# Shifted scores interleaved over four row tiles, one read of the scores by ScalarE, and a moved output projection in an attention block

## What was changed

Five edits. TensorE computes the shifted scores of both halves b in one go: the terms of maxima and masks first, then the products with b and j innermost, so that four consecutive matmuls use row tiles at partitions 0, 32, 64 and 96 and write four banks; before, b was the outer loop and two row tiles alternated. The output projection moves from between the two halves of the plain scores to ahead of both. ScalarE reads each half of the scores once (`probs`, exponential, with the new semaphore `exp_read`, which the plain scores now wait for), and makes `probs_high` from `probs` in SBUF with a copy (`exp_done` as before). Both exponentials stand ahead of both copies, and the layer norms of even steps follow the copies. On VectorE the tokens and statistics of group i+3 (even steps) and `parity_keys` (odd steps) move ahead of `low_attention`, with a matching swap on GpSimd.

```diff
@@ -476,22 +476,24 @@
                 pe.wait_ge(q_low_ready, g + 1)
                 pair, p = q // 2, q % 2
                 products = [(k_high[pair], q_high[pair]), (k_high[pair], q_low[pair]), (k_low[pair], q_high[pair])]
-                for b in range(2):
-                    for s in range(4):
+                for s in range(4):
+                    for b in range(2):
                         at = (b * 4 + s) * ROWS
                         for j in range(2):
                             tile = slice(TILE * j, TILE * (j + 1))
                             pe.matmul(scores[b][:, j, s * ROWS:(s + 1) * ROWS],
                                       aux_keys_wide[tile, at:at + WIDE], aux_bf[tile, :],
                                       start=(s == 0), stop=False, skip_group_check=True)
-                    for half in range(HALVES):
-                        for k, (ks, qs) in enumerate(products):
+                for half in range(HALVES):
+                    for k, (ks, qs) in enumerate(products):
+                        for b in range(2):
                             for j in range(2):
                                 r = 32 * (2 * b + j)
                                 mm = pe.matmul(heads_of(b, j, half, n),
                                                ks[r:r + 32, half, p, 0:n], qs[r:r + 32, p, half, :, :],
                                                start=False, stop=(half == 1 and k == 2), skip_group_check=True)
-                    mm.then_inc(shifted_done, 1)
+                            if half == 1 and k == 2:
+                                mm.then_inc(shifted_done, 1)
 
             def output_projection(g):
                 n = rows_of(g)
@@ -512,11 +514,11 @@
                 pe.wait_ge(q_plain_ready, g + 1)
                 pe.wait_ge(k_parity_ready, g + 1)
                 for b in range(2):
-                    if b == 1 and runs(g, -2):
+                    if b == 0 and runs(g, -2):
                         output_projection(g - 2)
                     if b == 1 and isinstance(g, int) and g == 1:
                         keep_busy(bank[1], AWAIT_EXP)
-                    wait(pe, exp_done, 2 * g - 1 + b)
+                    wait(pe, exp_read, 2 * g - 1 + b)
                     for j in range(2):
                         tile = slice(TILE * j, TILE * (j + 1))
                         pe.matmul(scores[b][0:n, j, 0:4 * ROWS], plain_queries[tile, 0:n],
@@ -721,21 +723,22 @@
                 act.activation(attn_high[:, :, 0:n], bank[0][:, 0:224].rearrange("p (c t) -> p c t", c=2)[:, :, 0:n],
                                ACT.Copy).then_inc(t2_copied, 1)
 
-            def exponentials(g):
-
+            def exponentials(g, b):
+
+                n = rows_of(g)
+                act.wait_ge(shifted_done, 2 * g + 1 + b)
+                wait(act, probs_low_ready, 2 * g - 1 + b)
+                act.activation(probs[0:n, b * 8:(b + 1) * 8, 0:n].rearrange("p (j s) t -> p j s t", j=2),
+                               scores[b][0:n, :, 0:4 * ROWS].rearrange("p j (s t) -> p j s t", s=4)[:, :, :, 0:n],
+                               ACT.Exp).then_inc(exp_read, 1)
+
+            def round_probs(g, b):
                 n = rows_of(g)
                 if isinstance(g, int) and g == 0:
                     act.wait_ge(probs_zeroed, 4)
-                for b in range(2):
-                    act.wait_ge(shifted_done, 2 * g + 1 + b)
-                    wait(act, probs_low_ready, 2 * g - 1 + b)
-                    wait(act, pv_done, 2 * g - 1 + b)
-                    for dst in (probs[0:n, b * 8:(b + 1) * 8, :], slots_of(probs_high, b, n)):
-                        ins = act.activation(dst[:, :, 0:n].rearrange("p (j s) t -> p j s t", j=2),
-                                             scores[b][0:n, :, 0:4 * ROWS].rearrange("p j (s t) -> p j s t", s=4)[:, :, :, 0:n], ACT.Exp)
-                    ins.then_inc(exp_done, 1)
-                    if g % 2 == 0 and g + 2 + b < GROUPS:
-                        layernorm(g + 2 + b, b)
+                act.wait_ge(exp_read, 2 * g + 1 + b)
+                wait(act, pv_done, 2 * g - 1 + b)
+                act.activation(slots_of(probs_high, b, n), probs[0:n, b * 8:(b + 1) * 8, 0:n], ACT.Copy).then_inc(exp_done, 1)
 
             def step(i, q):
                 p = q % 2
@@ -765,7 +768,20 @@
                 if p == 1 and runs(i, 1):
                     scale_queries(i + 1)
                 if runs(i, 0):
-                    exponentials(i)
+                    if p == 0:
+                        exponentials(i, 0)
+                        exponentials(i, 1)
+                        round_probs(i, 0)
+                        if runs(i, 2):
+                            layernorm(i + 2, 0)
+                        round_probs(i, 1)
+                        if runs(i, 3):
+                            layernorm(i + 3, 1)
+                    else:
+                        exponentials(i, 0)
+                        exponentials(i, 1)
+                        round_probs(i, 0)
+                        round_probs(i, 1)
                 if runs(i, 1):
                     round_values(i + 1, 1 - p)
                 if p == 0 and runs(i, 2):
@@ -923,11 +939,11 @@
                 if p == 0 and runs(i, 2):
                     inverse_deviation(i + 2, 0, aggr_done, eps_added, rstd_ready)
                     layernorm_shift(i + 2, 0)
-                if p == 0 and runs(i, -2):
-                    inverse_deviation(i - 2, SECOND, aggr2_done, eps2_added, rstd2_ready)
                 if p == 0 and runs(i, 3):
                     inverse_deviation(i + 3, 1, aggr_done, eps_added, rstd_ready)
                     layernorm_shift(i + 3, 1)
+                if p == 0 and runs(i, -2):
+                    inverse_deviation(i - 2, SECOND, aggr2_done, eps2_added, rstd2_ready)
                 if p == 1 and runs(i, 4) and i + 4 > 1:
                     low_patches(i + 4, p)
                 if p == 1 and runs(i, -2):
@@ -1106,13 +1122,13 @@
                         low_max(i)
                     if runs(i, 2):
                         token_statistics(i + 2)
-                    if runs(i, -2):
-                        second_statistics(i - 2)
-                    if runs(i, -1):
-                        low_attention(i - 1)
                     if runs(i, 3):
                         tokens(i + 3)
                         token_statistics(i + 3)
+                    if runs(i, -1):
+                        low_attention(i - 1)
+                    if runs(i, -2):
+                        second_statistics(i - 2)
                     if runs(i, -2):
                         second_layernorm(i - 2)
                 else:
@@ -1126,12 +1142,12 @@
                         divide(i - 1)
                     if runs(i, 0):
                         low_max(i)
+                    if runs(i, 1):
+                        parity_keys(i + 1)
                     if runs(i, -1):
                         low_attention(i - 1)
                     if runs(i, -2):
                         second_statistics(i - 2)
-                    if runs(i, 1):
-                        parity_keys(i + 1)
                     if runs(i, -2):
                         second_layernorm(i - 2)
                     if runs(i, 1):
```

More of the change, by code:

```diff
@@ L216, in vit_block @@
             sem(n) for n in ("t1_done", "q_done", "k_done", "v_done", "q_copied", "k_copied", "v_copied")]
-        scores_done, max_ready, mt_done, shift_high, shift_ready, shifted_done, exp_done = [
-            sem(n) for n in ("scores_done", "max_ready", "mt_done", "shift_high", "shift_ready", "shifted_done", "exp_done")]
+        scores_done, max_ready, mt_done, shift_high, shift_ready, shifted_done, exp_read, exp_done = [
+            sem(n) for n in ("scores_done", "max_ready", "mt_done", "shift_high", "shift_ready", "shifted_done", "exp_read", "exp_done")]
         pv_done, sum_inverted, attn_ready, t2_done, t2_copied, proj_done, h2_added = [
```

## The program it belongs to

```python
h = concat([cls_tok, patches(x) @ W.T + b + pos])            # 64 x 37 x 256
n = layernorm(h)
q, k, v = (heads(n @ W.T) * 256**-0.5 for W in (W_query, W_key, W_value))
scores = where(causal, q @ k.T * 16**-0.5, -inf)
weight = softmax(scores, axis=-1)
h = h + heads_back(weight @ v) @ W_proj * 256**-0.5
h = h + fp8_linear(layernorm(h))                             # one scale over all of it
```

## Where the time went without the edit

| | before |
|---|---|
| median of three runs | 316.35 us |
| the profiled execution's own time | 316.63 us |
| its span | 314.5 us |
| TensorE (matmul) busy | 278.4 us, 89% |
| VectorE busy | 242.8 us, 77% |
| GpSimd busy | 198.0 us, 63% |
| ScalarE busy | 185.4 us, 59% |
| granted TensorE clock, 60 to 264 us | 1.00 |
| wait of TensorE and its weight loads for `probs_high` at the plain scores, 60 to 264 us | 5.7 + 4.0 us |

### Its profile

The page is one execution under the profiler, slowest core; times in us unless marked ns, Lnnn a source line. Parts: engine busy times, 40 slices in busy tenths (PEclk is TensorE's granted clock), DMA queues, the critical chain, the costliest instruction groups (busy, mean ns, idle before and its releaser), DMA issues.

```text
span 314.5 us, 8115 instructions
## 1 busy us (share of the span) xinstructions
PE 278.4 (89%) x3095; PEld 222.9 (71%) x3095; DVE 242.8 (77%) x590; ACT 185.4 (59%) x326; POOL 198.0 (63%) x264
## 2 busy tenths in 40 slices
PE   7689999999999999999999999999999999436773
PEld 4568688779778778787887897797787767324442
DVE  3348677879888889788888888797887866667882
ACT  4337764773684575576557647736834752079972
POOL 4444967977976976986887779779666765100000
PEclk9799999999999999999999999999999999955555
DMA  7702030030020020110200300300000000002332
GB/s 241 229 19 87 0 91 3 2 89 0 2 90 2 6 83 3 46 45 2 75 16 0 90 2 1 89 2 2 3 1 2 2 0 2 1 3 58 87 89 77
DMA packets 8068, 12.91 MB, mean 41 GB/s; under 512 B 1600, under 2 KB 4318, under 8 KB 8030
## 3 DMA queue, kind: packets, MB, share of 16 engines
q1 hardware_dynamic: 8030, 12.39, 13.8%
HBM read 9.97 MB, written 2.42 MB: 39 GB/s over the span
## 4 chain that ended last, share of the span: by engine, by line
PE 37%; ACT 24%; issue 21%; DVE 4%; ACTq 0%; POOL 0%; POOLq 0%; DVEq 0%
PE bank L376 13%; ACT probs_high L734 6%; ACT probs L734 5%; PE scores L522 4%; PE bank L505 3%; PE scores L491 3%; PE bank L413 3%; PE scores L527 3%; ACT ln L675 2%; ACT ln_high L688 2%; ACT x_high L669 2%; ACT q_full L700 2%; PE bank L537 2%; ACT ffn_t L796 2%; DVE y_fp L1251 1%
## 5 line engine op out<-in xcount | busy, mean ns | idle before, releaser
L916 POOL TENSOR_TENSOR probs_low<-probs,probs_high 111x888 f16<-111x888 f32 (+1 forms) x44 | 79.6, 1830 | 12.0 <-ACT probs_high L734 12.0
L1034 DVE TENSOR_REDUCE row_max<-scores 111x8 f32<-111x888 f32 (+1 forms) x44 | 46.0, 1046 | 4.8 <-PE scores L527 4.5
L734 ACT ACTIVATE probs<-scores 111x888 f32<-111x888 f32 (+1 forms) x44 | 39.7, 903 | 10.3 <-PE scores L491 10.3
L734 ACT ACTIVATE probs_high<-scores 111x888 f16<-111x888 f32 (+1 forms) x44 | 39.9, 906 | 0.0
L877 POOL TENSOR_TENSOR var_eps<-mean_var,eps_col 111x1 f32<-111x1 f32 (+1 forms) x44 | 8.9, 203 | 46.2 <-DVE mean_var L999 23.3
L376 PE MATMUL bank<-w_tok_high,x_high 128*111 128x256 f32 (+1 forms) x120 | 35.3, 294 | 0.5 <-DVE h L991 0.5
L376 PE MATMUL bank<-w_tok_high,x_low 128*111 128x256 f32 (+1 forms) x120 | 33.5, 280 | 0.0
L376 PE MATMUL bank<-w_tok_low,x_high 128*111 128x256 f32 (+1 forms) x120 | 33.5, 279 | 0.0
L894 POOL TENSOR_TENSOR x_low<-x_sb,x_high 128x666 fp32r<-128x666 f32 (+1 forms) x20 | 31.3, 1567 | 2.7 <-ACT x_high L669 2.7
L1067 DVE TENSOR_REDUCE weighted<-bank 111x68 f32<-111x204 f32 (+1 forms) x88 | 27.4, 361 | 5.7 <-PE bank L413 5.6
L721 ACT ACTIVATE attn_high<-bank 128x222 fp32r<-128x222 f32 (+1 forms) x22 | 7.7, 348 | 36.6 <-PE bank L460 36.6
(11 more groups left out here) (149 smaller groups left out, 812.0 us busy)
## 6 DMA issues: line engine op xcount, KB each, us to landing
x_sb<-x_groups SPq DMA_DIRECT2D x22, 333.0 KB, 3.0
out<-h SPq DMA_DIRECT2D x10, 192.0 KB
w_tok_sb<-w_tok SPq DMA_DIRECT2D x2, 384.0 KB, 4.1
out<-h SPq DMA_DIRECT2D x10, 30.0 KB
w_k_sb<-w_k SPq DMA_DIRECT2D x1, 256.0 KB, 7.7
w_q_sb<-w_q SPq DMA_DIRECT2D x1, 256.0 KB, 7.9
w_v_sb<-w_v SPq DMA_DIRECT2D x1, 256.0 KB, 7.9
w_ffn_sb<-w_ffn SPq DMA_DIRECT2D x1, 256.0 KB, 5.4
```

The source lines that it names most:

```text
L734: ins = act.activation(dst[:, :, 0:n].rearrange("p (j s) t -> p j s t", j=2), scores[b][0:n, :, 0:4 * ROWS].rearrange("p j (s t) -> p j s ...
L916: pool.tensor_tensor(slots_of(probs_low, b, n), probs[0:n, part, 0:n], slots_of(probs_high, b, n), ALU.subtract).then_inc(probs_low_ready, 1)
L1034: dve.tensor_reduce(row_max[0:n, :, 4 * b:4 * (b + 1)], scores[b][0:n, :, 0:4 * ROWS].rearrange("p j (s t) -> p j s t", s=4)[:, :, :, 0:n] ...
```

## On the chip

Run time went up by 19.1%.

The kernel after the change takes 377.1 us, the median of four runs (376.09 to 377.32), against 316.4 us (315.99 to 317.45) before: the ratio is 1.191, with a 95% interval of 1.187 to 1.194. The change makes the kernel 60.7 us slower. The prediction was 312 us.

What follows compares the result with a forecast made beforehand. TensorE's order was taken to bound a 22.2 us round of two steps, with short gates by ScalarE and GpSimd. About 0.5 us saved a round over some ten rounds, less new gates, gave 312 us, range 308.5 to 318.5.

Steps and rivals of the forecast that it cites:

- four tiles overlap as two do: Shifted scores on TensorE: 24 matmuls take 0.6 us instead of 1.2, both halves ready about 1.45 us after the stage begins.
- The rival of the prediction: Shifted scores: weight loading or PSUM writes keep four tiles at 0.10 us a pair; about 320 us; slower given 0.28.
- The even step: Plain scores end about 1.5 us earlier, but transposes wait for ScalarE's second layer norm, ending near 149.4; nothing gained.
- The odd step: Next patches start 1.7 us sooner, but GpSimd's subtractions end near 162.3, holding the values' second half; about 0.5 us gained.
- ScalarE's work stays four passes of about 0.8 us: Even step on ScalarE: four passes of about 0.8 us and two layer norms, unchanged in amount.

## Looking back

### Why the prediction was wrong

The forecast was 312 us, some 4 us faster; the kernel became 60.7 us slower. The main cause of the outcome is a swap of two pieces of GpSimd's code, which the prediction did not price at all. The change moved the computation of the second layer norm's rstd directly ahead of GpSimd's two subtractions for `probs_low` in even steps. VectorE's layer norm `normed` waits for that rstd, so it is now released in the instant in which GpSimd starts the subtractions: 144.71 against 144.70 us in one step. It then takes 3.8 us instead of 0.41, as long as both subtractions (3.69 us), and VectorE's later work, for which TensorE waits, comes late with it. That this is the cause is shown from three sides. The swap made alone in the kernel before gives 379.0 us, against 377.1 for the whole change and 316.4 without any. The whole change with that swap alone undone gives 332.0 us. The whole change with one wait added, so that GpSimd starts only when `normed` is done, gives 341.8 us.

The Trainium skill, page "SBUF — State Buffer", section "Who interferes with whom", says that VectorE and GpSimd share one pair of SBUF ports, that a VectorE instruction in a mode with two ports takes the pair, as `tensor_scalar` can when its operands meet that mode's conditions, and that whichever engine comes first holds it for the whole instruction while the other is blocked. The trace agrees: `normed` is a `tensor_scalar` with source and destination in SBUF, GpSimd's first subtraction started 0.01 us ahead of it, and it ended 0.14 us after the second. No trace shows the mode in which it ran. Not every VectorE instruction is held up: in the kernel after, the `tensor_reduce` behind `normed` took its usual 0.42 us beside a running GpSimd subtraction, and with GpSimd's order put back the addition to `h`, which has one operand in PSUM, took 0.41 us in the middle of the two for `probs_low`.

Point by point:

- That "four tiles overlap as two do": right. The shifted scores of both halves now use four row tiles of TensorE at a time instead of two. Their 24 products take 0.81 us, as 12 did before, and the stage from its first matmul to the next work takes 1.31 us instead of 2.23 (143.70 to 145.93 before); both halves were forecast ready after about 1.45. The first exponential starts 1.43 us after the stage begins instead of 1.22, 0.2 us later, where about 0.25 was forecast. The rival of the prediction, four tiles at half that rate, did not happen. The Trainium skill, page "TensorEngine Tiling (Array Packing)", section "Key Properties", says that different tiles can load weights and multiply in parallel, which these numbers bear out.
- The even step: the transposes of the layer norms need ScalarE's second layer norm, "TensorE waits there, and I count nothing gained". This is the step that failed. The idle time was seen, but only ScalarE was looked at as what ends it, and ScalarE's layer norm indeed came as forecast, 6.06 us after the transposes of the attention output start (about 6.0 forecast). The transposes also need VectorE's addition of the attention output, and in order before it stand `normed` and the row maxima. In the kernel after ScalarE's layer norm was done at 146.4 us, the addition at 151.9. The even step takes 17.1 to 18.8 us instead of 11.0. Even with GpSimd's order put back and the clock full, it takes 11.5 us: not nothing, but 0.5 us lost.
- No idle time was given a price in clock. Behind waits of 6.7 and 5.2 us TensorE works at 0.58 and 0.50 of its full clock and takes 6.9 and 8.0 us for what took 4.7. With the wait filled by idle matmuls and nothing else mended, the clock is full and the kernel takes 362.0 us: about 15 us of the 60.7 are the clock. Even the shorter wait for ScalarE's layer norm that had been forecast is not free. With the orders of before put back on both GpSimd and VectorE (329.1 us) it is 1.5 us, and seven of nine even steps have a mean clock of 0.86 or 0.87 and take 12.6 to 12.7 us. With GpSimd's order alone put back, filling the wait with idle matmuls takes the kernel from 332.0 to 324.3 us.
- The odd step: the next patches start 1.7 us sooner, but the product with the values must wait for GpSimd's subtractions, so that "1.7 us shrink to about 0.5 us". Measured 11.15 to 10.8 us, 0.35 us. The end of the step was right in kind: in one odd step the second half of that product starts 0.1 us after the subtractions end (167.26 and 167.16 us). The start was not: the patches wait up to 0.9 us for VectorE's `k_low` and come 0.6 to 0.9 us sooner instead of 1.7.
- "ScalarE's work stays four passes of about 0.8 us": right. Passes that follow each other start 0.8 us apart (144.92 and 145.73 us before); the copy from SBUF takes 937 ns in the mean, the exponential from PSUM that it replaces took 906, so reading the scores once saves ScalarE nothing.

So most of the loss is the held `normed` with the lower clock behind it; without the swap the rest of the change still loses some 15 us. With GpSimd's order put back and the idle matmuls in the wait, a round takes 22.3 to 22.7 us against 22.2: the 0.9 us that TensorE saves twice a round end in waits for ScalarE, VectorE and GpSimd. What the rest of the loss in that kernel is (324.3 against 316.5 us) stays open. Its traces show a lower clock at the start and the end, and in the last even step a wait of 1.9 us for `probs_low`, which the change made; no run tested either.

### What to carry to other kernels

Before an instruction is moved on GpSimd, look at what it releases on VectorE and at what GpSimd does next: if the released instruction needs the shared ports and GpSimd's next ones are long, the two start together and VectorE stands still for their whole length. Leave short work between them (332.0 us instead of 377.1 here), or let GpSimd wait for the short instruction; half a microsecond of waiting a round bought 35 us here. And when a change shortens TensorE's work in front of a wait for other engines, the time does not only fail to arrive: the idle time can cost the clock behind it as well.

### What the runs showed of the hardware that was not expected

- In eight of nine even steps of the kernel after, `normed` did not get in between GpSimd's two subtractions, which follow each other without a gap (1.87 us for the first, 3.69 for both); it stood until both were done. In the ninth, at 288.83 us, it took 1.98 us, about one subtraction, and the pair took 3.74 us. The swap alone in the kernel before gives the same picture, eight times 3.77 us and last 1.95 us. What decides between the two stays open.

```profile
288.83 1.98 DVE L1070 TENSOR_SCALAR normed<-h,mean_var,rstd 111x256 f32<-111x256 f32 x1 [1.60 <-POOL rstd L895]
```

- The Trainium skill, page "SBUF — State Buffer", section "Who interferes with whom", gives the lock per instruction. The step with 1.98 us agrees with that; in the eight others the wait lasted over two instructions, and the measurement decides.
- On the kernel after, a VectorE `tensor_tensor` with both inputs in SBUF (`w_fp`, started at 148.91 us beside GpSimd's `x_low`, which ended at 149.98) took 1.62 us instead of 0.68, so it is held up too.
- Waits of the same length cost the clock in some rounds and not in others. With the orders of before on both GpSimd and VectorE, TensorE waited 1.50 to 1.53 us at the transposes in all nine even steps of one execution; two of these steps kept a clock of 1.00 and took 11.1 and 11.25 us, the other seven had 0.86 or 0.87 and took 12.6 to 12.7 us.
